# Decoder layer on eight cores: second group's weights in two halves ahead of parameters and context, and projected ahead of the context

## The chip, the cores and the metric

One Trainium2 chip, 8 cores, one program on all of them. Each core works alone on its own inputs; there is no exchange between cores. The metric is the device time of one execution in microseconds, taken on the slowest core; a kernel's time is the median over its runs.

## The reference

One decoder layer with three sublayers, each followed by a residual and a layer norm (batch 4, 256 tokens, width 256):

```python
x = layernorm(x + attn(x))          # 16 query heads, 8 key/value heads of 128, q and k rms-normed
x = layernorm(x + mamba(ctx, z=x))  # selective scan, 256 channels, 16 states, gated by silu(x)
x = layernorm(x + ffn(x))           # ternary weights, relu squared, 8-bit activations
```

Attention: q, k, v = x Wq', x Wk', x Wv'; q and k are divided by their rms norm and weighted; scores are scaled and masked, then softmax, times v, times Wo'. The scan: x = ctx in_proj', a causal convolution of 4 taps over time, silu gives u; u x_proj' gives the low-rank time steps and B and C; dt = softplus(...); state = state exp(dt A) + dt u B; y = state C + D u.

## The kernel before, in words

Core 2b + h works on batch row b and gives out half h of its tokens (128 of them); attention and scan run over all 256 tokens. The five engines have a program each, written by hand in order; semaphores join them. Nothing is reordered at run time: an instruction that waits holds all behind it on its engine.

Attention runs over 8 groups (STEPS), one for each key/value head with its 2 query heads. For a group s and a token tile t (LT = 2 tiles of 128 tokens), `project(s, t)` multiplies x by the group's weights (256 x 512, in HC = 2 chunks of 128 rows) into the PSUM bank PA[:, t]. Group 0 has its weights beside x in `xw` and is done chunk by chunk by `project_first`. Groups 1 and 2 read `w_sb`, a ring of 4 slots, as they are; groups 3 to 7 (SPLIT) read them split into a high and a low part, which GpSimd makes (L480 and L483 for the halves of group 3, L492 and L498 for the others). Each fp32 matmul of the source shows as two records in the profile, so a group's four matmuls are eight records.

Per group then: ScalarE copies tile 0 of PA into `qkv` and VectorE tile 1 (`take_qkv`, L562 and L914); ScalarE squares and sums (L569); VectorE or ScalarE scales k (`take_k`, L944); TensorE transposes q and k (L1430, L1438); ScalarE or VectorE copy qT and kT out (L950 for kT); TensorE computes the scores into PC (L1452); VectorE takes the row maxima (`row_max`, L955); ScalarE exponentiates; GpSimd or ScalarE normalize; TensorE transposes, multiplies by v, and late in the kernel by Wo.

The scan's inputs are made beside that. TensorE multiplies the context by in_proj into PC, the banks that the scores use later (`project_context`, two matmuls, L1378; it waits for `par`, which holds parameters and context). VectorE adds the four taps for each of two channel chunks from PC into `conv` (`add_tap`, L931 for the first, L935 for the others; both of L1378 must be done first). Then silu: VectorE's magnitude (L1015), three functions on ScalarE, VectorE's L1020 in between, and u (L1025); TensorE's low-rank product (L1522), the time steps, softplus, A = -exp (L1029), and later 8 chunks k of: `decay` on ScalarE (two halves of two activations, L645), `input_of` (L354), `scan` on VectorE (L997), `output_of` (L1008).

What sets the order around the change: SyncE issues all loads from one queue, in this order: x with group 0's weights (2 x 384 KB), `par` (322 KB), group 1's weights (512 KB), two small ones, groups 2, 3, 4, and later groups as ring slots come free. TensorE's program begins

```python
first_products()        # warm up
project_first()         # group 0
project_context()
project(1, 0)
project(1, 1)
...
transpose_q(0); transpose_k(0); project(2, 0); scores(0); project(2, 1); low_rank()
```

VectorE's begins

```python
take_qkv(0); norm_weights()
add_tap(0, 0); add_tap(1, 0); add_tap(0, 1); add_tap(0, 2)
take_k(0)
add_tap(0, 3); add_tap(1, 1); add_tap(1, 2); add_tap(1, 3)
silu_magnitude(); take_kT(0); take_qkv(1); low_xT(); silu_exponent(); silu(0); silu(1); row_max(0)
```

`scores(0)` waits for kT, qT and all taps. GpSimd waits for `par` (two small flag matrices, L456), makes three constants, then waits for group 3's weights (L480), and after their first half for u.

Of the kernel before, what the change touches and what calls it, by code (L numbers as in the profile page):

```python
# [6 lines left out]
P = 128  # L7
CORES = 8
HEADS, KV_HEADS, HD = 16, 8, 128
# [4 lines left out]
LT = L // P  # L14
HC = HID // P
# [40 lines left out]
def decoder_layer(nc, params_ctx, x_w_first, masked_tile, dt_projT, w_qkvT, w_oT, c_fc, c_projT, out):  # L56
# [14 lines left out]
    with ctx:  # L71
        def sb(name, shape, dt=f32):
            return ctx.enter_context(nc.sbuf_tensor(name, shape, dt))

        def sem(name):
            return ctx.enter_context(nc.semaphore(name))


        par = sb("par", [P, PARAM_WIDTH + CTX_WIDTH])
        ctx_sb = par[:, PARAM_WIDTH:]  # L80
        xw = sb("xw", [P, HC, L + GW])
        xT_sb = xw[:, :, 0:L]
# [3 lines left out]
        w_sb = sb("w_sb", [P, RING, HC, GW])  # L86
# [109 lines left out]
        PA = ctx.enter_context(nc.psum_tensor("PA", [P, 2, 512], f32))  # L196
# [10 lines left out]
        par_in = sem("par_in")  # L207
        dtw_in = sem("dtw_in")
        first_in = [sem(f"first{c}_in") for c in range(HC)]
        tile_in = sem("tile_in")  # L210
        w_in = [None] + [sem(f"w{g}_in") for g in range(1, KV_HEADS)]
        wo_in = sem("wo_in")
        ffn_in = [[sem(f"fc{h}_in") for h in range(2)], [sem(f"pr{h}_in") for h in range(2)]]
        bc_stored = sem("bc_stored")
# [36 lines left out]
        dA_ready = sem("dA_ready")  # L251
# [8 lines left out]
        proj_done = sem("proj_done")  # L260
        qkv_ready = [sem(f"qkv{t}_ready") for t in range(LT)]
# [108 lines left out]
        def weights_split(eng, g):  # L370

            if g == WHOLE:
                eng.wait_ge(w_first_split, HC)
            else:
                eng.wait_ge(w_split, g - WHOLE)

        def weights_read(eng, g):

            if g in SPLIT:
                weights_split(eng, g)  # L380
            else:
                eng.wait_ge(proj_done, (g + 1) * LT)

        def reach(eng, s, value):

            if value > 0:
                eng.wait_ge(s, value)
# [5 lines left out]
        @block.sync  # L393
        def _(sp):
            for c in range(HC):
                sp.dma_start(xw[:, c], x_w_first[c]).then_inc(first_in[c], 16)

            sp.dma_start(par[:, :], params_ctx).then_inc(par_in, 16)

            def load_weights(g):  # L400

                if g > RING:
                    weights_read(sp, g - RING)
                sp.dma_start(w_sb[:, g % RING], w_qkvT[g - 1]).then_inc(w_in[g], 16)

            load_weights(1)
            sp.dma_start(tile_sb[:, :], masked_tile).then_inc(tile_in, 16)
            sp.dma_start(dtw_sb[BC:, :], dt_projT).then_inc(dtw_in, 16)
            for g in range(2, STEPS):
                load_weights(g)  # L410


            sp.wait_ge(xdbl_ready, 1)
            sp.dma_start(b_dram, xdbl[0:NS, :]).then_inc(bc_stored, 16)
            sp.dma_start(c_dram, xdbl[NS:BC, L - OWN:]).then_inc(bc_stored, 16)
            sp.wait_ge(bc_stored, 32)
            for q in range(QUARTERS):
                rows = slice(q * SN, (q + 1) * SN)
                sp.dma_start(b_all[:, rows], b_dram[rows].partition_broadcast(P)).then_inc(bc_loaded[q], 16)
                sp.dma_start(c_all[:, rows], c_dram[rows].partition_broadcast(P)).then_inc(bc_loaded[q], 16)  # L420
            sp.dma_start(wo_sb[:, :, :], w_oT).then_inc(wo_in, 16)

            for k, (w, src, rows) in enumerate(((fc_sb, c_fc, HC // 2), (pr_sb, c_projT, FC // 2))):
                for h in range(2):

                    weights_read(sp, RING + 2 * k + h)
                    sp.dma_start(w[:, h * rows:(h + 1) * rows], src[:, h * rows:(h + 1) * rows])\
                        .then_inc(ffn_in[k][h], 16)

            sp.wait_ge(xn_ready[2], 1)  # L430
            sp.dma_start(out, x3[:, 0]).then_inc(stored, 16)
            sp.wait_ge(stored, 16)
# [122 lines left out]
        def _(act):  # L555
# [82 lines left out]
            def decay(k, first):  # L638

                q, i = k // DC, k % DC  # L640
                act.wait_ge(dt_ready, i + 1)
                act.wait_ge(A_ready, 1)
                act.wait_ge(dA_free, k + 1)
                for n in range(first, first + SN // 2):
                    last = nc.scalar.activation(dA[:, k % 2, n, 1:], dt[:, i, 1:], ACT.Exp,  # L645
                                                scale=A[:, i, q * SN + n:q * SN + n + 1])
                if first > 0:
                    last.then_inc(dA_ready, 1)

            def sum_magnitudes(k, h):  # L650

# [150 lines left out]
            exponentials(1, 1)  # L802
            take_qT(2)
            decay(0, 0)
            take_qkv(3)
            squares(3, 0)
# [3 lines left out]
            take_pT(1)  # L810
            exponentials(2, 0)
            decay(0, 2)
            take_qT(3)
            exponentials(2, 1)
            take_qkv(4)
            squares(4, 0)
            decay(1, 0)
            squares(4, 1)
            decay(1, 2)
# [84 lines left out]
        def _(dve):  # L904
# [85 lines left out]
            def scan(k):  # L990
                reach(dve, prod_ready, k)
                if k == LATE:
                    dve.wait_ge(late_dBu_ready, 1)
                else:
                    dve.wait_ge(dBu_ready, min(k + 1, CHUNKS - 1))
                dve.wait_ge(dA_ready, k + 1)
                nc.vector.tensor_tensor_scan(st[:, :, :].rearrange("p n l -> p (n l)"),  # L997
                                             dA[:, k % 2].rearrange("p n l -> p (n l)"),
                                             dBu[:, k % 2].rearrange("p n l -> p (n l)"), 0.0, ALU.mult, ALU.add)\
                    .then_inc(dA_free, 1)  # L1000
# [263 lines left out]
            input_of(dve, 0)  # L1264
            input_of(dve, 1)
            scan(0)
            invert_sums(2)
            take_qkv(4)
# [5 lines left out]
            negate_max(3)  # L1274
            take_k(4)
            scan(1)
            take_kT(4)
            invert_sums(3)
# [84 lines left out]
        def _(pe):  # L1363
# [5 lines left out]
            def first_products():  # L1369

                pe.wait_ge(varied_ready, 1)
                for _ in range(WARM_UP):
                    nc.tensor.matmul(PD[:, 1, 0:P], varied, varied, start=True, stop=True)

            def project_context():
                pe.wait_ge(par_in, 16)
                for i in reversed(range(DC)):
                    nc.tensor.matmul(PC[:, i, 0:PAD + L], in_sb[:, i * P:(i + 1) * P], ctx_sb[:, :],  # L1378
                                     start=True, stop=True).then_inc(in_done, 1)

            def project_first():
                for c in range(HC):
                    pe.wait_ge(first_in[c], 16)
                    for t in range(LT):
                        last = nc.tensor.matmul(PA[:, t, :], xT_sb[:, c, t * P:(t + 1) * P], w_first[:, c],  # L1385
                                                start=(c == 0), stop=(c == HC - 1))
                        if c == HC - 1:
                            last.then_inc(proj_done, 1)

            def project(s, t):  # L1390

                reach(pe, qkv_ready[t], s)
                tokens = slice(t * P, (t + 1) * P)
                if s not in SPLIT:
                    pe.wait_ge(w_in[s], 16)
                    for c in range(HC):
                        last = nc.tensor.matmul(PA[:, t, :], xT_sb[:, c, tokens], w_sb[:, s % RING, c],  # L1397
                                                start=(c == 0), stop=(c == HC - 1))
                else:

                    pe.wait_ge(x_split, 2)
                    if s > WHOLE:
                        weights_split(pe, s)
                    pairs = [(c, i, j) for c in range(HC) for i, j in ((0, 0), (0, 1), (1, 0))]
                    for n, (c, i, j) in enumerate(pairs):
                        if s == WHOLE and (i, j) == (0, 0):
                            pe.wait_ge(w_first_split, c + 1)
                        last = nc.tensor.matmul(PA[:, t, :], xT_parts[i][:, c, tokens], w_parts[j][:, s % 2, c],  # L1408
                                                start=(n == 0), stop=(n == len(pairs) - 1))
                last.then_inc(proj_done, 1)  # L1410
# [180 lines left out]

            first_products()
            project_first()
            project_context()
            project(1, 0)
            project(1, 1)
            pe.wait_ge(const_ready, 3)
            pe.wait_ge(flag_ready, LT)
            pe.wait_ge(tile_in, 16)
# [164 lines left out]
```

## Time and profile before

| what | value |
|---|---|
| median of 3 runs | 112.16 us (111.91 to 113.41) |
| the profiled execution's own time | 112.04 us |
| its span, slowest core (core 2) | 110.3 us |
| spans of the eight cores | 109.2 to 110.3 us |
| TensorE, VectorE, ScalarE, GpSimd busy | 91%, 82%, 82%, 46% |

The span goes from the first to the last instruction of a core. PE is TensorE, DVE VectorE, ACT ScalarE, POOL GpSimd, SP SyncE. The profile page shows the slowest core; other cores can be asked for. Timelines give start and duration of each group of equal instructions that follow each other, and in brackets the idle time before them with what ended it. A matmul's duration includes its run through the array, so the pace is read from start to start.

### The profile page before, as it was taken

What the parts mean: (1) busy time and instruction counts of PE and PEld (TensorE: products, weight loads), DVE (VectorE), ACT (ScalarE), POOL (GpSimd) and SP (SyncE); (2) the same over time, 40 slices, a digit from 0 to 9 for tenths busy, and PEclk for the clock granted to TensorE, in tenths of its full rate; (3) what the DMA queues carried; (4) which work ended last, traced back from release to release, by engine and by line L of the source; (5) the groups of instructions that cost most, each with busy time, mean ns of one, the idle gap of its engine ahead of it and who ended that gap; (6) DMA issues with size and microseconds to landing.
All of it is one profiled execution on the core that took longest, in us unless ns stands there. A gap on an engine that the chain in (4) does not pass through costs nothing.

```text
span 110.3 us, 1788 instructions; the slowest of 8 cores (109.2 to 110.3 us)
## 1 busy us (share of the span) xinstructions
PE 100.3 (91%) x511; PEld 72.4 (66%) x511; DVE 90.7 (82%) x166; ACT 90.4 (82%) x289; POOL 51.1 (46%) x65
## 2 busy tenths in 40 slices
PE   5999989989979998998999998999999999989650
PEld 5745437466738766847866865897677788877520
DVE  0006997898998999796999999999999998888941
ACT  4009849996989999999999999997999799888720
POOL 7005150897149409979816213803794342407000
PEclk9999999999999999999999999999999999999996
DMA  2997960291468945999750000000000000000001
GB/s 50 263 272 257 311 196 10 39 293 61 114 103 222 279 188 222 336 351 369 294 199 6 0 0 0 0 0 6 0 0 3 0 0 0 6 0 3 0 0 48
DMA packets 3548, 12.41 MB, mean 113 GB/s; under 512 B 426, under 2 KB 594, under 8 KB 3410
## 3 DMA queue, kind: packets, MB, share of 16 engines
q1 hardware_dynamic: 3538, 12.29, 36.1%
q8 instruction: 4, 0.07, 0.3%
q14 instruction: 6, 0.05, 0.2%
HBM read 12.13 MB, written 0.16 MB: 111 GB/s over the span
## 4 chain that ended last, share of the span: by engine, by line
PE 58%; DVE 24%; issue 7%; ACT 5%; DMA 3%; DVEq 0%; ACTq 0%
PE PA L1513 13%; PE PC L1452 10%; PE PD L1493 7%; PE PA L1397 6%; DVE st L997 6%; PE PA L1385 4%; PE PA L1408 4%; DMA xw<-in_x_w_first 3%; DVE PB L955 3%; PE PD L1476 3%; DVE A L1029 2%; PE PB L1430 2%; DVE dBu L354 2%; PE PD L1488 2%; DVE kT L950 1%
## 5 line engine op out<-in xcount | busy, mean ns | idle before, releaser
L997 DVE TENSOR_TENSOR_SCAN st<-dA,dBu 128x1024 f32<-128x1024 f32 x8 | 19.6, 2452 | 0.1
L630 ACT ACTIVATE probs<-PC,nbias,rinv 128x256 f32<-128x256 f32 x32 | 17.6, 563 | 0.3 <-DVE nbias L961 0.2
L1452 PE MATMUL PC<-kT,qT 128*128 128x256 f32 x64 | 15.7, 386 | 2.4 <-issue 1.1
L1452 PEld LDWEIGHTS PC<-kT,qT 128*128 128x128 f32 x64 | 11.6, 190 | 7.8 <-issue 5.2
L505 POOL TENSOR_SCALAR probs<-probs,rsinv 128x256 f32<-128x256 f32 x24 | 12.0, 519 | 8.6 <-DVE rsinv L1113 8.6
L515 POOL TENSOR_TENSOR y_acc<-y_acc,prod 128x512 f32<-128x512 f32 x6 | 10.6, 1772 | 10.6 <-DVE prod L1008 10.6
L569 ACT ACTIVATE square<-qkv 128x128 bf16<-128x128 f32 x48 | 14.2, 297 | 1.1 <-DVE qkv L914 0.9
L1513 PE MATMUL PA<-wo_sb,attnT 128*128 128x256 f32 x64 | 14.8, 379 | 0.0
L1493 PE MATMUL PD<-pT,qkv 128*128 128x512 f32 x28 | 13.3, 598 | 0.7 <-DVE pT L983 0.7
L645 ACT ACTIVATE dA<-dt,A 128x255 f32<-128x255 f32 x32 | 13.9, 504 | 0.0
L1513 PEld LDWEIGHTS PA<-wo_sb,attnT 128*128 128x128 f32 x64 | 11.8, 190 | 1.9 <-issue 0.5
L914 DVE COPY qkv<-PA 128x512 f32<-128x512 f32 x8 | 5.4, 674 | 8.0 <-PE PA L1385 8.0
L955 DVE TENSOR_REDUCE PB<-PC 128x4 f32<-128x1024 f32 x7 | 8.6, 1229 | 2.3 <-PE PC L1458 2.3
L562 ACT ACTIVATE qkv<-PA 128x512 f32<-128x512 f32 x8 | 4.8, 594 | 6.8 <-PE PA L1385 6.2
L492 POOL TENSOR_SCALAR w_high<-w_sb 128x1024 fp32r<-128x1024 f32 x4 | 6.4, 1611 | 7.6 <-PE PA L1408 7.6
L498 POOL TENSOR_TENSOR w_low<-w_sb,w_high 128x1024 fp32r<-128x1024 f32 x4 | 9.5, 2376 | 0.1
L1408 PE MATMUL PA<-w_high,xT_high 128*128 128x512 f32 x20 | 9.0, 452 | 0.0
L569 ACT ACTIVATION_READ_ACCUMULATOR square<-qkv 128x1 f32 x48 | 9.0, 187 | 0.0
L354 DVE TENSOR_TENSOR dBu<-du,b_all 128x1024 f32<-128x1024 f32 x7 | 8.8, 1273 | 0.0
L1476 PE MATMUL PD<-ident,probs 128*128 128x128 f32 x60 | 8.1, 276 | 0.1
L1493 PEld LDWEIGHTS PD<-pT,qkv 128*128 128x128 f32 x28 | 4.9, 190 | 4.7 <-issue 4.5
L1408 PE MATMUL PA<-w_high,xT_low 128*128 128x512 f32 x20 | 7.9, 395 | 0.0
(181 smaller groups left out, 220.0 us busy)
## 6 DMA issues: line engine op xcount, KB each, us to landing
w_sb<-in_w_qkvT SPq DMA_DIRECT2D x7, 512.0 KB, 7.6
b_all<-b_scratch SPq DMA_DIRECT2D x4, 512.0 KB, 10.8
wo_sb<-in_w_oT SPq DMA_DIRECT2D x1, 2048.0 KB, 18.9
c_all<-c_scratch SPq DMA_DIRECT2D x4, 256.0 KB, 11.7
w_sb<-in_c_fc SPq DMA_DIRECT2D x2, 512.0 KB, 18.7
w_sb<-in_c_projT SPq DMA_DIRECT2D x2, 512.0 KB, 6.2
xw<-in_x_w_first SPq DMA_DIRECT2D x2, 384.0 KB, 4.5
par<-in_params_ctx SPq DMA_DIRECT2D x1, 322.5 KB, 6.6
```

Source lines behind the costliest of these rows:

```text
L354: eng.tensor_tensor(dBu[:, k % 2], du[:, i].unsqueeze(1).to_broadcast([P, SN, L]), b_all[:, q * SN:(q + 1) * SN], ALU.mult)\
L505: last = nc.gpsimd.tensor_scalar(probs[:, s % 2, t, j], probs[:, s % 2, t, j], rsinv[:, s % 2, t * REP + j:t * REP + j + 1], 1.0, ALU.mult ...
L569: last = nc.scalar.activation(square[:, t, j], qkv[:, s % 3, t, j * HD:(j + 1) * HD], ACT.Square, accum_out=ssq[:, s % 2, r:r + 1])
L630: last = nc.scalar.activation(probs[:, s % 2, t, j], PC[:, t, j * L:(j + 1) * L], ACT.Exp, bias=nbias[:, s % 2, k:k + 1], scale=rinv[:, s ...
L645: last = nc.scalar.activation(dA[:, k % 2, n, 1:], dt[:, i, 1:], ACT.Exp, scale=A[:, i, q * SN + n:q * SN + n + 1])
L955: nc.vector.tensor_reduce(mx, PC[:, :, :].rearrange("p t (j k) -> p (t j) k", j=REP), AX.X, ALU.max).then_inc(mx_ready, 1)
L997: nc.vector.tensor_tensor_scan(st[:, :, :].rearrange("p n l -> p (n l)"), dA[:, k % 2].rearrange("p n l -> p (n l)"), dBu[:, k % 2].rearra ...
L1408: last = nc.tensor.matmul(PA[:, t, :], xT_parts[i][:, c, tokens], w_parts[j][:, s % 2, c], start=(n == 0), stop=(n == len(pairs) - 1))
L1452: nc.tensor.matmul(PC[:, t, j * L:(j + 1) * L], qT[:, j * L + t * P:j * L + (t + 1) * P], kT[:, :], start=(j == 0), stop=False, skip_group ...
L1476: last = nc.tensor.transpose(probsT(s, c)[:, j * L + t * P:j * L + (t + 1) * P], probs[:, s % 2, t, j, c * P:(c + 1) * P], ident[:, :])
L1493: last = nc.tensor.matmul(PD[:, 0, :], qkv[:, s % 3, c, (REP + 1) * HD:], pT[:, c], start=(c == 0), stop=(c == LT - 1))
L1513: last = nc.tensor.matmul(PA[:, t, 0:HID], attnT[:, h, tokens], wo_sb[:, h], start=False, stop=(h == HEADS - 1), skip_group_check=True)
```

## The change

Three edits. SyncE's queue: the weights of group 1 go ahead of `par`, in two transfers, one for each chunk of 128 rows, each with a semaphore of its own. TensorE: group 1 is projected by a new function `project_second`, chunk by chunk (both tiles of chunk 0, then both of chunk 1), ahead of `project_context`. ScalarE's decays: each half now counts on `dA_ready`, and the scan waits for two counts per chunk. Programs of VectorE and GpSimd keep their order.

```diff
-        w_in = [None] + [sem(f"w{g}_in") for g in range(1, KV_HEADS)]
+        second_in = [sem(f"second{c}_in") for c in range(HC)]
+        w_in = [None, None] + [sem(f"w{g}_in") for g in range(2, KV_HEADS)]
...
-            sp.dma_start(par[:, :], params_ctx).then_inc(par_in, 16)
-
...
-            load_weights(1)
+            for c in range(HC):
+                sp.dma_start(w_sb[:, 1, c], w_qkvT[0][:, c]).then_inc(second_in[c], 16)
+            sp.dma_start(par[:, :], params_ctx).then_inc(par_in, 16)
...
-                if first > 0:
-                    last.then_inc(dA_ready, 1)
+                last.then_inc(dA_ready, 1)
...
-                dve.wait_ge(dA_ready, k + 1)
+                dve.wait_ge(dA_ready, 2 * (k + 1))
...
+            def project_second():
+
+                for c in range(HC):
+                    pe.wait_ge(second_in[c], 16)
+                    for t in range(LT):
+                        reach(pe, qkv_ready[t], 1)
+                        last = nc.tensor.matmul(PA[:, t, :], xT_sb[:, c, t * P:(t + 1) * P], w_sb[:, 1, c],
+                                                start=(c == 0), stop=(c == HC - 1))
+                        if c == HC - 1:
+                            last.then_inc(proj_done, 1)
...
             first_products()
             project_first()
+            project_second()
             project_context()
-            project(1, 0)
-            project(1, 1)
```

TensorE behind its warm-up, from the last half of group 0 (L1385) to the first transposes of q. PA holds the projections, PC the context products. Before:

```order
L1385 MATMUL PA<-xw 128x512 [waits first1_in]
L1385 MATMUL PA<-xw 128x512
L1378 MATMUL PC<-par 128x259 [waits par_in]
L1378 MATMUL PC<-par 128x259
L1397 MATMUL PA<-w_sb,xw 128x512 [waits w1_in,qkv0_ready]
L1397 MATMUL PA<-w_sb,xw 128x512
L1397 MATMUL PA<-w_sb,xw 128x512 [waits w1_in,qkv1_ready]
L1397 MATMUL PA<-w_sb,xw 128x512
L1600 TENSOR_LOAD tile_sb [waits tile_in,flag_ready,const_ready]
L1600 ISA x2
L1430 MATMUL PB<-ident,qkv 128x128 [waits qkv1_ready,qkv0_ready]
```

And the same place now:

```order
L1385 MATMUL PA<-xw 128x512 [waits first1_in]
L1385 MATMUL PA<-xw 128x512
L1396 MATMUL PA<-w_sb,xw 128x512 [waits qkv0_ready,second0_in]
L1396 MATMUL PA<-w_sb,xw 128x512 [waits qkv1_ready]
L1396 MATMUL PA<-w_sb,xw 128x512 [waits qkv0_ready,second1_in]
L1396 MATMUL PA<-w_sb,xw 128x512 [waits qkv1_ready]
L1378 MATMUL PC<-par 128x259 [waits par_in]
L1378 MATMUL PC<-par 128x259
L1610 TENSOR_LOAD tile_sb [waits tile_in,flag_ready,const_ready]
L1610 ISA x2
L1441 MATMUL PB<-ident,qkv 128x128 [waits qkv1_ready,qkv0_ready]
```

The four matmuls of group 1 moved ahead of the two context products, and alternate between the two tiles.

SyncE's queue from its first load on. Before:

```order
L396 DMA xw<-in_x_w_first 128x768 x2
L398 DMA par<-in_params_ctx 128x645
L404 DMA w_sb<-in_w_qkvT 128x1024
L407 DMA tile_sb<-in_masked_tile 1x1
L408 DMA dtw_sb<-in_dt_projT 8x256
L404 DMA w_sb<-in_w_qkvT 128x1024 x3
```

Now:

```order
L397 DMA xw<-in_x_w_first 128x768 x2
L406 DMA w_sb<-in_w_qkvT 128x512 x2
L407 DMA par<-in_params_ctx 128x645
L408 DMA tile_sb<-in_masked_tile 1x1
L409 DMA dtw_sb<-in_dt_projT 8x256
L403 DMA w_sb<-in_w_qkvT 128x1024 x3
```

`par` moved behind the weights of group 1, which are two transfers of half the size.

## Rows read from the trace of the kernel before

**Rows 1.** The page: chain that ended last by engine; VectorE and clock in 40 slices.

```profile
PE 58%; DVE 24%; issue 7%; ACT 5%; DMA 3%; DVEq 0%; ACTq 0%
...
DVE  0006997898998999796999999999999998888941
...
PEclk9999999999999999999999999999999999999996
```

**Rows 2.** Timeline of TensorE, core 2: start us, us, engine, line, operation, count.

```profile
8.90 1.04 PE L1378 MATMUL PC<-par 128*128 128x259 f32 x4
9.81 3.67 PE L1397 MATMUL PA<-w_sb,xw 128*128 128x512 f32 x8
13.32 0.60 PE L1430 MATMUL PB<-ident,qkv 128*128 128x128 f32 x4
...
16.36 1.97 PE L1452 MATMUL PC<-kT,qT 128*128 128x256 f32 x8 [0.51 <-issue]
```

**Rows 3.** Timeline of VectorE, core 2, from the first copy to negating A.

```profile
9.10 0.69 DVE L914 COPY qkv<-PA 128x512 f32<-128x512 f32 x1 [8.00 <-PE PA L1385]
...
9.97 1.00 DVE L931 TENSOR_SCALAR conv<-PC,par 128x256 f32<-128x256 f32 x2
...
11.80 0.47 DVE L944 TENSOR_SCALAR qkv<-qkv,rinv 128x128 f32<-128x128 f32 x2
12.19 1.91 DVE L935 SCALAR_TENSOR_TENSOR conv<-PC,par,conv 128x256 f32<-128x256 f32 x4
14.21 1.65 DVE L1015 SCALAR_TENSOR_TENSOR sig<-conv 128x512 f32<-128x512 f32 x1
15.79 0.47 DVE L950 TENSOR_SCALAR kT<-PB,wqk 128x256 f32<-128x256 f32 x1
...
22.77 2.29 DVE L1029 TENSOR_SCALAR A<-expA 128x32 f32<-128x32 f32 x1
```

**Rows 4.** Timeline of GpSimd, core 2: parts of the split weights.

```profile
13.34 0.62 POOL L480 TENSOR_SCALAR w_high<-w_sb 128x512 fp32r<-128x512 f32 x1 [3.27 <-DMA w_sb<-in_w_qkvT]
14.05 1.27 POOL L483 TENSOR_TENSOR w_low<-w_sb,w_high 128x512 fp32r<-128x512 f32 x1
...
22.67 2.35 POOL L498 TENSOR_TENSOR w_low<-w_sb,w_high 128x1024 fp32r<-128x1024 f32 x1
```

**Rows 5.** Timelines of TensorE, core 7 (two rows) and core 4 (one).

```profile
8.87 1.04 PE L1378 MATMUL PC<-par 128*128 128x259 f32 x4
10.77 3.67 PE L1397 MATMUL PA<-w_sb,xw 128*128 128x512 f32 x8 [0.86 <-DMA w_sb<-in_w_qkvT]
...
10.61 3.67 PE L1397 MATMUL PA<-w_sb,xw 128*128 128x512 f32 x8 [1.33 <-DMA w_sb<-in_w_qkvT]
```

**Rows 6.** Timelines of VectorE, core 2 (two rows), core 1 (two): group 2's maximum, last statistics.

```profile
34.86 1.23 DVE L955 TENSOR_REDUCE PB<-PC 128x4 f32<-128x1024 f32 x1 [0.55 <-PE PC L1458]
...
106.28 0.43 DVE L1132 BATCH_NORM_STATS2 stats<-PB 128x6 f32<-128x256 f32 x1 [1.00 <-PE PB L1589]
...
34.03 1.23 DVE L955 TENSOR_REDUCE PB<-PC 128x4 f32<-128x1024 f32 x1 [0.55 <-PE PC L1458]
...
105.48 0.43 DVE L1132 BATCH_NORM_STATS2 stats<-PB 128x6 f32<-128x256 f32 x1 [1.00 <-PE PB L1589]
```

**Rows 7.** Timeline of VectorE, core 0: the silu magnitude.

```profile
14.20 0.69 DVE L1015 SCALAR_TENSOR_TENSOR sig<-conv 128x512 f32<-128x512 f32 x1
```

**Rows 8.** Timeline of VectorE, core 1: negating A.

```profile
22.57 0.17 DVE L1029 TENSOR_SCALAR A<-expA 128x32 f32<-128x32 f32 x1
```

**Rows 9.** Timeline of GpSimd, core 7: low part of group 3's first half.

```profile
14.75 1.58 POOL L483 TENSOR_TENSOR w_low<-w_sb,w_high 128x512 fp32r<-128x512 f32 x1
```

**Rows 10.** Timeline of ScalarE, core 2: decays of chunk 5.

```profile
74.34 1.72 ACT L645 ACTIVATE dA<-dt,A 128x255 f32<-128x255 f32 x4
```

**Rows 11.** Timeline of VectorE, core 2: scan of chunk 5.

```profile
79.06 2.29 DVE L997 TENSOR_TENSOR_SCAN st<-dA,dBu 128x1024 f32<-128x1024 f32 x1
```

## The prediction

> **What bounds the kernel now.** I began with the chain that ended last, by engine: TensorE holds 58% of it and VectorE 24% [rows 1]. The share says "TensorE", but a share is an average, so I went on to the stage that the change touches, the first 25 us, in the timelines of TensorE [rows 2], VectorE [rows 3] and GpSimd [rows 4] of the slowest core. The reader is to see three things in them.
>
> First, TensorE runs on without a gap from the first group over the context products (from 8.90) and the second group (from 9.81) to the transposes at 13.32. Only other cores wait for the second group's weights: core 7 by 0.86 us, core 4 by 1.33 us [rows 5]. That wait is what the change can take away.
>
> Second, VectorE [rows 3] stands right behind the context products: they end at 8.90 + 1.04 = 9.94 and the first tap of the convolution starts at 9.97. From there VectorE is busy almost without a pause: taps, the scaling of k (11.80), taps until 14.10, the silu magnitude (14.21), the copy of kT (15.79 to 16.26). The scores of group 0 start on TensorE at 16.36 [rows 2], 0.10 us after kT. So on this core the first scores follow VectorE, and VectorE follows the context products.
>
> Third, I looked at how a lead or a lag at this point arrives at the end. On core 2 and core 1 the row maximum of group 2 starts at 34.86 and 34.03, the last statistics at 106.28 and 105.48 [rows 6]: 71.42 and 71.45 us apart, though the cores came to 34 us with 0.83 us between them. Nothing in the remaining 71 us takes up a shift. What is lost before 34 us is lost at the end.
>
> **The change part by part.** The profiled execution took 112.04 us with a span of 110.3 us, so 1.74 us lie around the span; it stands 0.12 us under the median of 112.16.
>
> *Order on TensorE.* The second group (four matmuls, eight records) goes ahead of the context products. Eight records take 13.32 - 9.81 = 3.51 us from start to start [rows 2]. Its waits cost nothing on core 2: tile 0 needs ScalarE's copy, which followed the first group's tile 0 as VectorE's copy (9.10) followed tile 1, so some 0.9 us earlier; tile 1 needs VectorE's copy, 9.10 + 0.69 = 9.79, and TensorE comes to it at 8.90 + 3.51/4 = 9.78. The two context products then start at 8.90 + 3.51 = 12.41 and the first tap at 12.41 + 1.07 = 13.48 instead of 9.97: +3.51 us. TensorE has done the same work by 13.4 as before, so for it nothing is won on this core.
>
> *What queues behind the taps.* VectorE's own order is unchanged: the k scaling, the kT copy, the copy of the second group's tile 1, low_xT and u all stand behind the taps. So they all wait. From first tap to silu magnitude 14.21 - 9.97 = 4.24 us. The magnitude took 1.65 us here, since GpSimd's w_low (14.05 + 1.27 = 15.32) held it: on core 0, without that, it took 0.69 us [rows 3, 4, 7]. After the change w_low is over long before the magnitude (13.48 + 4.24 = 17.72), as w_low waits for group 3's weights, whose bytes stand as far back in the queue as before. That gives 0.96 us back: kT starts 15.79 - 14.21 - 0.96 = 0.62 us after the magnitude and takes 0.47. kT is out at 13.48 + 4.24 + 0.62 + 0.47 = 18.81 instead of 16.26: +2.55 us on core 2.
>
> *A new meeting on the port.* The k scaling now comes 1.83 us (11.80 - 9.97) after a first tap at about 13.5, that is about 15.3, where w_low runs on some cores. That an operation of this sort (TENSOR_SCALAR, SBUF to SBUF) is held until GpSimd is through is in the trace: negating A, 128x32, took 2.29 us beside a w_low of 2.35 us, and 0.17 us on core 1, where it was first [rows 3, 4, 8]. Core 2: w_low ends at 15.32, nothing lost. Core 7: context products before at 8.87, so first tap 8.87 + 3.51 + 1.07 = 13.45, k scaling 15.28, w_low from 14.75 to 16.02 [rows 5, 9]: 0.74 us lost, and kT at 13.45 + 5.33 + 0.74 = 19.52 (5.33 is the 4.24 + 0.62 + 0.47 from above).
>
> The taps themselves could be held by w_low too. No tap stands beside one in this trace. The bounds: 0, as the taps from 12.19 to 14.10 lost nothing beside GpSimd's w_high (13.34), and 1.27, one whole w_low. I take 0, the nearest row being the same instruction; the other end (1.27 in place of the 0.74, +0.5 us) stays for the range. The Trainium skill ("SBUF — State Buffer", Who interferes with whom) says that VectorE contends with GpSimd's reads when it has two inputs in SBUF or works in a 2-port mode, and not with at most one SBUF input. A tap reads PSUM and one SBUF tensor, so by that rule it is free as well; the held magnitude, with both inputs in SBUF, agrees with 1.65 against 0.69 us.
>
> *Order on the queue.* Par goes behind the 512 KB of weights. The second half of the weights can land no later than all of w1 landed before, and TensorE needs it 1.76 us after the start of the group: core 7 had w1 by 10.77 and needs the half at 10.63, core 4 had it at 10.61. As 322 KB of par no longer stand ahead, I take 0; the bound is 0.6 us. Par is then the last of the same bytes and lands about where w1 did (10.77 on core 7), wanted at 8.87 + 3.51 = 12.38 there, so it is covered with 1.6 us to spare. GpSimd's small operations behind par move with it by some 2 us, within the 3.27 us for which GpSimd waits ahead of w_high [rows 4].
>
> *dA_ready.* Each half of a decay now counts. Only chunks 2 and 5 run their second half first, and chunk 5's four activations are done at 74.34 + 1.72 = 76.06, three us before its scan at 79.06 [rows 10, 11]. I take nothing for chunk 2 as well, whose scan also has VectorE's own rows ahead of it; were its last half late by its own length, half of 1.72, it would be +0.9 us.
>
> *The sum.* Behind kT each core has the shape of core 2 before, because there too the scores started 0.10 us after kT, u followed VectorE, and negating A lost the port by 0.10 us (22.77 against 22.67). So span = 110.3 + (slowest core's kT - 16.26) = 110.3 + 19.52 - 16.26 = 113.56, and with 1.74 around it **115.3 us**, 3.1 more than the median.
>
> **The rivals.**
> *Luck on the port.* If on the slowest core w_low misses the k scaling (-0.74), or A is negated ahead of w_low (from A to the row maximum 34.03 - 22.57 = 11.46 on core 1, 34.86 - 22.77 = 12.09 on core 2: -0.63), the time is 114.6, with both 113.9; I take 114.2. For it: margins of 0.1 us. Against it: the slowest of eight cores counts.
>
> *The TensorE clock falls.* TensorE now waits for the k scaling (about 14.0 to 15.9) and again for kT (about 17.8 to 18.9). The granted clock was full, 2.4 GHz, in every slice before the last [rows 1]; the longest wait in this stage that I have a row for is core 4's 1.33 us. Should it fall to 1.2 GHz over the first scores, the next group's second tile and the low rank product (8 records of 256 columns, 4 of 512, 4 of 256, at 0.22 and 0.44 us from 3.51/8: 4.4 us), they could take up to twice as long, +4.4; I take 118 us, as a fall over part of it. The Trainium skill ("TensorE: Matmul & The Clock Gate", HAM oscillation) warns that idle gaps between bursts put the array back to its lower clock. Against it, TensorE still works between the two waits.
>
> *Weights late or taps held:* +0.5 to +0.6, some 115.9.
>
> *Slack on VectorE, not slower.* If VectorE had 3.5 us of idle time behind the taps, the delay would vanish there, and the cores that waited for w1 would win: core 2 stays at 110.3, the time is 112.0. It decides at a pause of 2.55 us or more between the taps and negating A. VectorE's slices from 11.0 to 24.8 us stand at 9, 9, 7, 8 and 9 tenths [rows 1]: of 2.76 us each at most 0.1 + 0.1 + 0.3 + 0.2 + 0.1 are idle, 2.2 us in all, and part of that waits on what is itself late. So this is nearly excluded. The change does do what it says: in the order the second group stands ahead, and w1's wait is gone.
>
> **How the numbers follow.** Forecast 0.67 (its own range 114.5 to 116.2), luck 0.15, late weights or held taps 0.08, clock 0.06, slack 0.04. A measurement of this kernel tells about 2% from no change, 2.24 us: the limits are 109.9 and 114.4. Luck at 114.2 falls within, and half a chance of the forecast's lower rim; slack is within, with a little beyond. So faster 0.02, same 0.17, slower 0.81. The range reaches from just under both lucks (113.7) to late weights with a core that got its inputs late (116.8); the clock case is left out above, slack below.
>
> **What would show it.** Right: in the profile after, the first tap starts near 13.5, the k scaling is held on some cores, the magnitude takes 0.69, the first scores start at 18.8 to 19.6 with idle time before them released by kT, and the distance from there to the end is as before (about 94 us). Wrong: the first scores at 16 to 17 (the taps were not what they waited for), or scores at 19 with an end under 112 (a slack that I did not see), or a granted clock under 1.00 around 15 to 20.

## The result and the profile after

The changed kernel takes 115.58 us, median of 4 runs (115.26 to 115.98), against 112.38 us of the kernel before beside it: ratio 1.030, 95% interval 1.027 to 1.034. It is slower. The profiled execution took 115.87 us with a span of 114.0 us on cores 1 and 3, the slowest. Lines after L1396 have moved down by 11.

TensorE's timeline on core 1, beside [rows 2, 5]; the matmuls of L1396 are the second group, L1441 and L1449 the transposes of q and k, L1408 group 2, L1463 the first scores:

```profile
9.57 3.71 PE L1396 MATMUL PA<-w_sb,xw 128*128 128x512 f32 x8
13.11 1.04 PE L1378 MATMUL PC<-par 128*128 128x259 f32 x4
13.98 0.60 PE L1441 MATMUL PB<-ident,qkv 128*128 128x128 f32 x4
17.06 0.44 PE L1449 MATMUL PB<-ident,qkv 128*128 128x128 f32 x2 [2.48 <-DVE qkv L944]
17.34 3.38 PE L1408 MATMUL PA<-w_sb,xw 128*128 128x512 f32 x4
20.51 2.13 PE L1463 MATMUL PC<-kT,qT 128*128 128x256 f32 x8
```

The second group runs without any wait for its weights; that holds on all eight cores. The context products start at 13.11, and behind the q transposes there is now a wait of 2.48 us, ended by VectorE's k scaling. VectorE's timeline on the same core, beside [rows 3], up to kT:

```profile
9.68 0.69 DVE L914 COPY qkv<-PA 128x512 f32<-128x512 f32 x1 [8.59 <-PE PA L1385]
10.29 0.15 DVE L918 SCALAR_TENSOR_TENSOR wqk<-par 128x1 f32<-128x1 f32 x1
14.19 1.00 DVE L931 TENSOR_SCALAR conv<-PC,par 128x256 f32<-128x256 f32 x2 [3.75 <-PE PC L1378]
15.10 0.99 DVE L935 SCALAR_TENSOR_TENSOR conv<-PC,par,conv 128x256 f32<-128x256 f32 x2
16.01 1.00 DVE L944 TENSOR_SCALAR qkv<-qkv,rinv 128x128 f32<-128x128 f32 x2
16.93 1.90 DVE L935 SCALAR_TENSOR_TENSOR conv<-PC,par,conv 128x256 f32<-128x256 f32 x4
18.95 0.69 DVE L1015 SCALAR_TENSOR_TENSOR sig<-conv 128x512 f32<-128x512 f32 x1
19.56 0.47 DVE L950 TENSOR_SCALAR kT<-PB,wqk 128x256 f32<-128x256 f32 x1
```

This is where the time went: VectorE stands idle for 3.75 us until the context products are done, and its whole queue starts at 14.19 instead of 9.97. The two k scalings took 1.00 us instead of 0.47, as GpSimd's w_low ran until 16.73 beside them; the silu magnitude, held before, took 0.69. GpSimd on core 1, beside [rows 4, 9]:

```profile
15.47 1.26 POOL L484 TENSOR_TENSOR w_low<-w_sb,w_high 128x512 fp32r<-128x512 f32 x1
```

kT is out at 19.56 + 0.47 = 20.03, and 114.0 - 20.03 = 93.97 us remain; in the kernel before it was 16.26 and 110.3 - 16.26 = 94.04.

One thing is new. The mean granted clock of four cores (1, 3, 4 and 5, at 0.980 to 0.984) is below that of any core in the profile before (0.991 and more). The clock line of core 1's page in 40 slices, and the stretch in numbers (length and busy us by engine, clock, DMA share, GB/s):

```profile
PEclk9999995899999999999999999999999999999998
```

```profile
16.00:18.00 2.00, 0.94 (x4) 0.52 (x5) 1.97 (x6) 0.00 (x0) 0.73 (x1) 0.89 0.04 16
18.00:20.00 2.00, 2.00 (x4) 0.61 (x2) 1.85 (x5) 0.32 (x1) 0.00 (x0) 0.50 0.00 0
20.00:22.00 2.00, 2.00 (x7) 1.58 (x7) 1.83 (x4) 1.95 (x9) 0.00 (x0) 0.75 0.00 0
```

From 18 to 20 us it is 0.50, that is 1.2 instead of 2.4 GHz; the fall comes just after the wait, when TensorE is at work again. Group 2's four records took 3.38 us, the same form 1.88 on cores at full clock. Cores by span and clock:

```profile
core 0: 112.1 us, clock 1.000
core 1: 114.0 us, clock 0.981
core 2: 112.8 us, clock 0.992
core 3: 114.0 us, clock 0.984
...
core 7: 112.4 us, clock 1.000
```

Did the fall cost anything here? Core 1's first scores start at 20.51, 0.48 us after kT. But behind them VectorE's negation of A is held by GpSimd until the long w_low is done, whenever it starts. VectorE (first) and GpSimd (second) on core 1:

```profile
27.08 1.76 DVE L1029 TENSOR_SCALAR A<-expA 128x32 f32<-128x32 f32 x1
```

```profile
26.45 2.36 POOL L499 TENSOR_TENSOR w_low<-w_sb,w_high 128x1024 fp32r<-128x1024 f32 x1
```

A is done at 28.84, w_low at 28.81. GpSimd follows u, and u does not follow TensorE: w_low starts 6.42 us after kT here and 6.41 on core 2 of the kernel before. Negating A starts 7.05 us after kT here, 7.24 on core 3 and 6.50 on the cores at full clock, so 0.55 and 0.74 us of TensorE's lateness vanish in that hold. That is why kT to the end is 93.97 us in spite of the slow clock; over all eight cores, whatever their clock, it is 93.97 to 94.06.

### The profile page after: what moved, and what is told of

Read it like the earlier page. It is cut to its first block, busy times and chain, and to the rows that moved or that the text cites. A ratio compares the mean times of both kernels' runs of the same rounds, so it can differ in the third digit from the quotient of the medians.

```text
span 114.0 us, 1789 instructions; the slowest of 8 cores (112.1 to 114.0 us)
## 1 busy us (share of the span) xinstructions
PE 102.7 (90%) x511; PEld 73.2 (64%) x511; DVE 89.6 (79%) x166; ACT 90.5 (79%) x289; POOL 51.1 (45%) x65
## 4 chain that ended last, share of the span: by engine, by line
PE 58%; DVE 25%; issue 6%; ACT 5%; DMA 3%; DVEq 0%; ACTq 0%
PE PA L1524 12%; PE PC L1463 10%; PE PD L1504 6%; DVE st L997 6%; PE PA L1385 4%; PE PA L1408 4%; PE PA L1419 4%; DMA xw<-in_x_w_first 3%; PE PA L1396 3%; DVE PB L955 3%; PE PD L1487 3%; DVE qkv L944 2%; DVE dBu L355 2%; PE PD L1499 2%; DVE A L1029 1%
## 5 line engine op out<-in xcount | busy, mean ns | idle before, releaser
L997 DVE TENSOR_TENSOR_SCAN st<-dA,dBu 128x1024 f32<-128x1024 f32 x8 | 19.6, 2450 | 0.1
L1463 PE MATMUL PC<-kT,qT 128*128 128x256 f32 x64 | 15.9, 389 | 1.3 <-DVE kT L950 0.7
L1463 PEld LDWEIGHTS PC<-kT,qT 128*128 128x128 f32 x64 | 11.9, 194 | 7.0 <-issue 4.3
## 6 DMA issues: line engine op xcount, KB each, us to landing
c_all<-c_scratch SPq DMA_DIRECT2D x4, 256.0 KB, 11.3
```

What stands on the lines that cost most here:

```text
L1463: nc.tensor.matmul(PC[:, t, j * L:(j + 1) * L], qT[:, j * L + t * P:j * L + (t + 1) * P], kT[:, :], start=(j == 0), stop=False, skip_group ...
```

## The experiments

All ratios are against the kernel before, timed beside them, with 95% intervals. A difference under 2% is not called faster or slower; where smaller ones are used, their intervals carry the argument. One table carries the readings: for the slowest core of each profile (and two others) the start of the first tap, the moment at which kT is out, the span, and the difference of the last two.

| kernel, core | first tap | kT out | span | kT to end |
|---|---|---|---|---|
| before, 2 | 9.97 | 16.26 | 110.3 | 94.0 |
| context first on TensorE, 2 | 11.38 | 16.99 | 111.0 | 94.0 |
| only the halves, 7 | 9.41 | 15.17 | 109.7 | 94.5 |
| only the counts, 4 (clock 0.978) | 9.52 | 18.36 | 112.5 | 94.1 |
| context between the tiles, 0 | 12.18 | 18.29 | 112.3 | 94.0 |
| changed, 1 | 14.19 | 20.03 | 114.0 | 94.0 |
| par first on the queue, 4 | 14.91 | 20.24 | 114.3 | 94.1 |
| waits filled, 1 | 13.53 | 19.92 | 113.9 | 94.0 |
| k on ScalarE, 3 (clock 0.999) | 13.98 | 19.05 | 113.1 | 94.1 |
| k on ScalarE, 7 (clock 0.967) | 13.79 | 18.85 | 114.6 | 95.8 |
| VectorE's queue emptied, 2 (clock 0.976) | 13.93 | 18.99 | 113.4 | 94.4 |
| k on ScalarE and filled, 0 | 13.70 | 18.76 | 112.7 | 93.9 |
| all three on the changed one, 6 | 13.95 | 19.02 | 112.3 | 93.3 |
| before with A early, 6 | 10.38 | 16.81 | 110.0 | 93.2 |
| before with A early and k on ScalarE, 4 | 9.92 | 16.08 | 109.7 | 93.6 |
| the same, 7 (clock 0.975) | 10.11 | 15.17 | 110.9 | 95.7 |

The 94.0 us hold where the first scores follow kT by 0.1 us at full clock. In the kernel before that is so on core 2 alone. On its other cores the scores start 0.50 to 1.04 us behind kT, as TensorE is late there, on six of the seven after a wait for the second group's weights of 0.51 to 1.33 us, and the distance is 94.0 to 94.8 us. Core 7 of "only the halves" is such a core too.

### Which part of the change: the queue, TensorE's order, the halves, the counts

**Queue undone (par ahead of the two halves again).**

```diff
+            sp.dma_start(par[:, :], params_ctx).then_inc(par_in, 16)
             for c in range(HC):
                 sp.dma_start(w_sb[:, 1, c], w_qkvT[0][:, c]).then_inc(second_in[c], 16)
-            sp.dma_start(par[:, :], params_ctx).then_inc(par_in, 16)
```

> The changed kernel with par ahead of the two halves of the weights again; TensorE still projects the second group ahead of the context. My theory (TensorE's order holds VectorE's taps back): as slow as the changed kernel, ratio to before 1.025 to 1.04, first tap again at 13 to 14 us; a little later still where the halves now come 1.1 us later than TensorE wants them. Rival (par behind 512 KB of weights is what costs): back to 1.00 to 1.01.

Ratio 1.035 (1.029 to 1.040). Undoing the queue gains nothing and leans to the slow side, though the interval overlaps that of the change. TensorE on core 4, the slowest:

```profile
10.30 3.70 PE L1396 MATMUL PA<-w_sb,xw 128*128 128x512 f32 x8 [1.67 <-DMA w_sb<-in_w_qkvT]
13.84 1.04 PE L1378 MATMUL PC<-par 128*128 128x259 f32 x4
```

TensorE waits 1.67 us for the weights, and on five other cores 0.34 to 1.05 us, and the context is later still: the first taps start at 12.98 to 14.91. So the queue edit does what it is meant to do for TensorE's new order, and the loss is not its doing.

**TensorE's order undone (context first), queue as changed.**

```diff
-            project_second()
             project_context()
+            project_second()
```

> The changed kernel with the context products ahead of the second group again on TensorE, par still behind the weights on the queue. My theory: the first tap starts when par has landed, about 10.3 to 10.9 plus 1 us, so at 11.3 to 12.0, and TensorE loses the 1.4 to 2 us that it waits for par; first scores at 17.0 to 17.8, ratio 1.005 to 1.015. Rival (the queue order is what costs): 1.025 or more. Rival (nothing but TensorE's order costs, the wait for par is free): 1.00.

Ratio 1.015 (1.009 to 1.021). About half of the loss is gone. What the profile shows of the rest is the wait for par, which now lands behind the weights. TensorE on core 2:

```profile
10.20 1.14 PE L1378 MATMUL PC<-par 128*128 128x259 f32 x4 [1.37 <-DMA par<-in_params_ctx]
```

The first tap starts at 11.38, kT is out at 16.99, 0.73 us later than before, and the span is 0.7 us longer. The first taps came at 10.54 to 11.38 over the cores, mostly ahead of the 11.3 to 12.0 that I expected. The profiled execution took 112.86 us and the median is 113.87, so the profile does not show the whole 1.5%. Of the three others, one took 113.66 us at full clock; in the other two the slowest core's mean clock was 0.979 and 0.975, so part of the 1.5% is the clock's.

**Context between the two tiles: half the delay.**

```diff
-            project_second()
+            project_second(0)
             project_context()
+            project_second(1)
```

> The changed kernel with the context products between the two tiles of the second group: half of the delay. My theory: the first tap starts 1.75 us earlier than in the changed kernel, at 11.3 to 12.3 us, kT at 16.7 to 17.9, ratio 1.008 to 1.018, about half of the loss. Rival (a threshold, such as the clock or the wait for par): all or none of the loss, 1.028 or 1.000.

Ratio 1.012 (1.006 to 1.018). Half the matmuls ahead of the context, some 40% of the loss; the first taps started at 11.4 to 12.4 us over the cores, with every clock at 0.995 or more. On core 0, one of the two slowest:

```profile
12.18 0.99 DVE L931 TENSOR_SCALAR conv<-PC,par 128x256 f32<-128x256 f32 x2 [1.96 <-PE PC L1378]
13.99 1.27 DVE L944 TENSOR_SCALAR qkv<-qkv,rinv 128x128 f32<-128x128 f32 x2
```

kT came at 16.8 to 18.3, later than expected at the upper end, as the k scaling was held on cores 0 and 6 (1.27 and 1.40 us instead of 0.47). All or none, as the rival had it, is out. One step between the ends fits a price in proportion; it does not prove one.

**Only the halves (queue and TensorE's order both undone).**

> The changed kernel with par first on the queue and the context first on TensorE: only the split of the second group's weights into halves, and the two tiles in turn, are left (with the counting). My theory: cores that waited for w1 wait less, but the first scores follow VectorE, so 0.995 to 1.002. Rival (the wait for the second group's weights sets the time of the slowest core): 0.990 to 0.995, 0.5 to 1.1 us less.

Ratio 1.004 (1.000 to 1.008), a little above my range. The split with tiles in turn takes no time off. Core 7, the slowest, still waited for the weights:

```profile
10.30 3.70 PE L1396 MATMUL PA<-w_sb,xw 128*128 128x512 f32 x8 [0.93 <-DMA w_sb<-in_w_qkvT]
```

So splitting the transfer did not remove this wait (two cores have one in this profile, six in the profile before), and the run says nothing on what its removal would bring; that wasn't tried by itself. The clock is mixed into this ratio: in four of the seven executions that it is taken from, the slowest core's mean clock was 0.975 to 0.980 (112.69 to 113.11 us); the other three took 111.46 to 112.62. A gain of a few tenths of a microsecond at full clock is therefore not excluded. What the run does say is that next to nothing of the change's 3.2 us lies in the halves.

**Only the counts.**

```diff
-                if first > 0:
-                    last.then_inc(dA_ready, 1)
+                last.then_inc(dA_ready, 1)
...
-                dve.wait_ge(dA_ready, k + 1)
+                dve.wait_ge(dA_ready, 2 * (k + 1))
```

> The kernel before with only the counting of the decays changed (each half counts, the scan waits for two). My theory: no cost, ratio 0.998 to 1.002, no scan waits for ScalarE. Rival (the scans of chunks 2 and 5 now wait for the later half): up to 1.01, with idle time of VectorE ahead of a scan released by ScalarE's decay.

Ratio 0.999 (0.995 to 1.002). The scans on core 1 have an empty list of what they waited for:

```profile
L996 DVE TENSOR_TENSOR_SCAN st<-dA,dBu x8: 2275/2288/3189, 39.0 to 87.9; 128x1024 f32<-128x1024 f32 x8
its engine sat idle before it (us, times) until:
who waited for it (us, times):
  POOL dBu L354: 5.0, 1
```

The profiled execution took 114.30 us, 2 us over the median, and for another reason. On core 4 TensorE waited 2.34 us for the second group's weights, and the clock read 0.51 from 12 to 14 us:

```profile
11.82 5.37 PE L1396 MATMUL PA<-w_sb,xw 128*128 128x512 f32 x8 [2.34 <-DMA w_sb<-in_w_qkvT]
```

The second group took 5.37 us instead of 3.67 there, and kT came at 18.36. The old order can be hit in this way through the very wait that the change takes away.

### Is it VectorE's chain? A first test that failed, and why

**k scaled by ScalarE.**

```diff
             inverse_norms(0)
+            scale_k(0)
             high_xT()
...
-            take_k(0)
```

> The changed kernel, but group 0's k is scaled by ScalarE right behind its inverse norms instead of by VectorE between the taps. My theory (the span is the moment at which kT is out plus 94 us, and VectorE behind the taps sets that moment): 0.4 us of k scaling and up to 0.9 us for which GpSimd held it go, first tap to kT 4.9 us on every core, ratio to before 1.018 to 1.026. Rival (TensorE or ScalarE sets the first scores): unchanged against the changed kernel, 1.030 or more.

Ratio 1.033 (1.028 to 1.038): no gain, and outside my range. kT did come out earlier, but the clock fell on seven cores (0.967 to 0.985). TensorE, freed from its wait for k, ran ahead and then stood idle for 2.83 us in one piece. Core 4:

```profile
13.81 1.88 PE L1408 MATMUL PA<-w_sb,xw 128*128 128x512 f32 x4
18.53 3.75 PE L1463 MATMUL PC<-kT,qT 128*128 128x256 f32 x8 [2.83 <-DVE kT L951]
22.07 0.42 PE L1469 MATMUL PC<-mask,ident 128*128 128x256 bf16 x1
22.29 3.10 PE L1408 MATMUL PA<-w_sb,xw 128*128 128x512 f32 x4
```

The scores took 3.75 us instead of 1.97, the next tile 3.10 instead of 1.88. Core 3, whose clock stayed at 0.999, ends 94.1 us after its kT; core 7, at 0.967, 95.8 us. Here the slow clock costs 1.7 us. About half of that shows at A: on core 7 it is done 9.71 us after kT, 0.96 us after w_low, on core 3 8.79 us after kT, so 0.9 us lie past what the hold can hide. Where the rest arises I have not traced. Core 3 stood idle for the same 2.83 us and kept its clock, so a wait of this length does not always bring a fall.

**VectorE's queue emptied ahead of the taps** (k on ScalarE, and low_xT, the copy of the second group's tile 1 and its squares ahead of what waits for the taps).

```diff
             norm_weights()
+            low_xT()
+            take_qkv(1)
             add_tap(0, 0)
...
             take_kT(0)
-            take_qkv(1)
-            low_xT()
             silu_exponent()
```

> The changed kernel with VectorE's idle time ahead of the taps used: k scaled by ScalarE, low_xT and the copy of the second group's tile 1 ahead of the taps on VectorE, and its squares ahead of the silu on ScalarE. My theory: what stood behind the taps needlessly is 0.4 + 0.6 + 0.6 us plus the port; kT comes out 4.9 to 5.0 us after the first tap, u 1 us earlier; ratio 1.012 to 1.022, so still slower than before, because the taps themselves start 3.5 us late. Rival (all of the loss is what queues behind the taps, not the taps): 1.000 to 1.005.

Ratio 1.031 (1.025 to 1.037), outside my range too. The clock was at 0.975 to 0.985 on five cores. Nor did the edit reach its aim: the copy waits for the last of the second group, so on core 2 the first tap started at 13.93 with the copy right before it, 1.41 us after the start of the context products instead of 1.07. I didn't run it with the waits filled; how much it would bring at full clock stays open.

**The waits filled, nothing else.**

```diff
             transpose_q(0)
+            pe.wait_ge(warm_ready, 1)
+            keep_warm(22)
             transpose_k(0)
             project(2, 0)
+            keep_warm(10)
             scores(0)
```

> The changed kernel, with 22 idle products of 128 columns on TensorE in its wait for the scaled k and 10 in its wait for kT, so that the granted clock should not fall at 16 to 20 us (in the changed kernel it fell on four cores, to 1.2 GHz). My theory: clock 0.99 to 1.00 on all cores, no second group's product of group 2 at 3 us, and the time unchanged (ratio 1.026 to 1.034), as the first scores wait for kT anyway. Rival (the fall costs time): 0.5 to 1.5 us less, ratio 1.017 to 1.025.

Ratio 1.028 (1.023 to 1.033), clock 0.993 to 1.000 on all cores. The wait for k is filled in part only, 1.79 us of it stay idle on core 1, but that was enough to keep the clock. The changed kernel's own loss (1.030) is therefore not the clock's: with it restored, the time is the same within the interval.

**k on ScalarE and the wait filled.** The edit of "k scaled by ScalarE" with 40 idle products ahead of the first scores; the 22 and 10 of the last run are not in it.

> The changed kernel with group 0's k scaled by ScalarE, as in the run that did not gain, and 40 idle products of 128 columns on TensorE in its wait for kT. In that run the first scores came 0.6 us earlier but the clock then fell to 1.2 GHz on seven of eight cores, and from kT to the end it was 95.8 instead of 94.0 us on the slowest. My theory (the fall ate the gain): clock 0.99 or more on all cores, kT to the end 94 us again, ratio to before 1.017 to 1.026. Rival (k scaling was never on the path): 1.028 to 1.034 at a full clock.

Ratio 1.021 (1.016 to 1.027), clock 0.993 to 0.999. Core 0, VectorE up to kT:

```profile
17.67 0.69 DVE L1016 SCALAR_TENSOR_TENSOR sig<-conv 128x512 f32<-128x512 f32 x1
18.28 0.48 DVE L951 TENSOR_SCALAR kT<-PB,wqk 128x256 f32<-128x256 f32 x1
```

With the clock held, taking k out of VectorE's chain takes the ratio from 1.030 (and 1.028 for the filled waits alone) to 1.021, and the clock is worth 1.033 - 1.021 = 1.2% to this edit (these two intervals are apart). The intervals of 1.030 and 1.021 just touch, and those of 1.028 and 1.021 overlap; the profiles, where kT comes 5.06 us after the first tap on every core instead of 5.3 to 6.2, point the same way. VectorE's chain is on the path; the clock had hidden that.

### Other versions

**A negated early, on the kernel before.**

```diff
             silu(1)
+            negate_A()
             row_max(0)
...
             take_kT(1)
-            negate_A()
```

> The kernel before with negating A moved on VectorE from behind kT of group 1 to behind u, ahead of GpSimd's long w_low. My theory: A takes 0.2 us on every core instead of up to 2.3, and from the first scores to the end it is 0.6 us less on the cores that lost the port: ratio 0.993 to 0.998. Rival (the hold is hidden by ScalarE's exponentials): 0.999 to 1.001.

Ratio 0.993 (0.990 to 0.997): a gain of 0.7% on the kernel before, too small to be called faster by the 2%, but with its whole interval under 1. VectorE on core 6:

```profile
14.62 1.79 DVE L1015 SCALAR_TENSOR_TENSOR sig<-conv 128x512 f32<-128x512 f32 x1
16.34 0.47 DVE L950 TENSOR_SCALAR kT<-PB,wqk 128x256 f32<-128x256 f32 x1
...
19.98 0.17 DVE L1029 TENSOR_SCALAR A<-expA 128x32 f32<-128x32 f32 x1
```

A takes 0.17 us instead of up to 2.29, and kT to the end is 93.2 us on this core, 93.2 to 93.6 over the cores, instead of 94.0. The magnitude is still held (1.79 us) where w_low starts just ahead of it.

**The same with k on ScalarE.**

> The kernel before with A negated early and k scaled by ScalarE: an attempt at a version that beats both. Where kT sets the first scores it comes 0.4 us earlier; where TensorE does, nothing: ratio to before 0.988 to 0.995. Rival (ScalarE has no room there, it runs from 8.2 to 13.5 us without a pause, and the second group's squares and qT come 0.7 us later): 0.995 to 1.002.

Ratio 0.995 (0.992 to 0.998), at the upper end of my range, and no better than A alone. At full clock the slowest is core 4, where TensorE comes late from its wait for the weights and the scores start 1.04 us after kT. In the profiled execution the clock of core 7 fell (0.975, 0.50 from 24 to 26 us), and it ends 95.7 us after its kT, 2.1 us later than core 4 does.

**All three on the changed kernel** (k on ScalarE, wait filled, A early).

> The changed kernel with all three: k scaled by ScalarE, idle products in the wait for kT, A negated early. My theory: kT 4.9 us after the first tap and 93.3 us from there to the end: spans of 111.6 to 112.6 us, ratio 1.008 to 1.018. What is left against the early-A kernel of before is then the taps' start alone, 3.5 us less what VectorE's chain gave back. Rival (the loss lies in the gaps around the taps, not in their start): 0.995 to 1.003.

Ratio 1.015 (1.010 to 1.021). Even so mended it stays about 2% behind its counterpart on the old order (1.015 against 0.995). Its slowest core has the first tap at 13.95 and kT at 19.02; core 4 of the counterpart, the slowest at full clock, has 9.92 and 16.08. What is left is the start of the taps, 4.03 us later. The old order loses 1.10 of them again, as its kT waits for TensorE on that core (6.16 us from tap to kT instead of 5.06).

## Why the prediction was right, and where it was not

*Order on TensorE:* as forecast. From the second group's start to the first tap it was to be 4.58 us; it was 14.19 - 9.57 = 4.62. No core waited for the second group's weights.

*VectorE behind the taps:* as forecast. From first tap to kT 5.33 us and the hold; it was 20.03 - 14.19 = 5.84 = 5.31 + 0.53. The magnitude took 0.69 us on every core.

*The meeting on the port:* as forecast in kind, up to 0.74 us; it was 0.53 on core 1 and 0.86 on core 3. The Trainium skill ("SBUF — State Buffer", Who interferes with whom) says that copies and tensor_scalar can run in 2-port modes that need the port pair shared with GpSimd, and that whichever engine comes second is blocked for the other's whole instruction; the k scaling at 1.00 instead of 0.47 us beside w_low agrees. The taps beside w_low were priced at 0, with 1.27 as the other end: on core 1 two taps from 15.10 took 0.99 us with w_low beside them from 15.47, the same as without. 0 was right.

*kT to the end:* forecast 94.04 us; 93.97 in the changed kernel and 93.9 to 94.1 wherever the scores followed kT at full clock and A stayed where it was. The rival of slack on VectorE is refuted by the shift itself and by the half step between. There was some slack, but on other cores: the prediction rests on core 2, the only one where kT set the first scores. On the others the scores started 0.4 to 0.9 us later than kT allowed, so that much of a delay of kT costs them nothing. It did not matter in the end, as even the fastest core of the changed kernel (112.1 us) is behind the slowest of the kernel before.

*The slowest core:* sized a little low, because I took the wrong core. I used core 7's start of the context products, 8.87, to get kT at 19.52. Core 6 of the same trace starts them later and has w_low beside the k scaling for longer:

```profile
9.28 1.04 PE L1378 MATMUL PC<-par 128*128 128x259 f32 x4
14.63 1.80 POOL L483 TENSOR_TENSOR w_low<-w_sb,w_high 128x512 fp32r<-128x512 f32 x1
```

By the prediction's own steps the first tap would be at 9.28 + 3.51 + 1.07 = 13.86, the k scaling at 15.69, held until 16.43 (0.74), and kT at 13.86 + 5.33 + 0.74 = 19.93, a span of 114.0. In the profiled execution the second group started at 9.57 on the slowest core, and kT came at 20.03. The span was 114.0 instead of 113.56, with 1.87 instead of 1.74 us around it: that execution took 115.87 us. The median is 115.58, against 115.3 forecast.

*The clock:* this step failed. I gave a fall a chance of 0.06 and +2.7 us, and named a clock under 1.00 at 15 to 20 us as a sign that the forecast was wrong. It fell on four cores (0.980 to 0.984), and cost nothing, since the lateness of TensorE was less than the hold of A behind it. Both the chance and the price were off. That the forecast survived its own sign is luck: nothing in it counted on the hold of A. The fall also moved the first scores: they came at 20.51 on core 1, with no idle time before them, where I had named 18.8 to 19.6 with a wait for kT (on cores 0, 2, 6 and 7, at full clock there, that wait was 0.91 to 0.92 us). A price showed itself when k was moved: 1.7 us on the slowest core.

*Halves, par, counts:* each next to nothing in the changed kernel, as forecast. With the context first, par behind the weights does cost: kT comes 0.73 us later in the profile, and the ratio is 1.015, with falls of the clock in it.

## What to carry to other kernels

Before moving work ahead on one engine, ask what stands behind the work that is passed, on every engine: here TensorE did the same work in the same time, and the loss was VectorE's queue behind two small products. Where all cores agree on the distance from some instruction to the end, as those of the changed kernel do, a change ahead of it is priced by when that instruction comes. Where they don't agree, as in the kernel before, ask on each core which engine comes last, and work out the new time for every core before taking the slowest. And when an edit shortens a chain but the time doesn't move, look at the granted clock before giving up the theory; fill the wait and measure again.

## What the runs showed of the hardware

TensorE's clock went from 2.4 to 1.2 GHz after single waits as short as 1.96 us, on core 4 of the changed kernel (first two rows; the clock read 0.65 from 16 to 17 us and 0.50 from 17 to 19). Core 7 of the same execution waited 1.96 us too and kept 1.000 (last two):

```profile
15.66 0.44 PE L1449 MATMUL PB<-ident,qkv 128*128 128x128 f32 x2 [1.96 <-DVE qkv L944]
15.94 3.25 PE L1408 MATMUL PA<-w_sb,xw 128*128 128x512 f32 x4
...
15.43 0.44 PE L1449 MATMUL PB<-ident,qkv 128*128 128x128 f32 x2 [1.96 <-DVE qkv L944]
15.70 1.88 PE L1408 MATMUL PA<-w_sb,xw 128*128 128x512 f32 x4
```

So the length of one wait doesn't settle it. The Trainium skill ("TensorE: Matmul & The Clock Gate", HAM oscillation — how this bites in real kernels) lays such falls to idle gaps between bursts of matmuls. The falls traced here all follow such a gap, though not every gap of that length brought one. Idle products of 128 columns in the gaps kept all cores at 0.992 or more in the three profiles that have them. A 128x32 operation of VectorE took 0.17 us, or up to 2.31, by whether it came before or after GpSimd's w_low.
